# Plane sums of an expert layer: one operand of the VectorE add comes from PSUM

**Trace summary.** One profiled execution on the slowest core, in us unless ns is written; L12 is line 12 of the kernel. 1 busy time (PEld: TensorE's weight loads), 2 busy tenths in 40 slices (PEclk: granted clock), 3 DMA queues, 4 the chain that ended last, 5 costly groups with the idle time before them and its releaser, 6 DMA issues. The chain is left out here.

```text
span 373.5 us, 6632 instructions
## 1 busy us (share of the span) xinstructions
PE 322.7 (86%) x1884; PEld 226.0 (60%) x1884; DVE 252.2 (68%) x821; ACT 183.3 (49%) x478; POOL 239.6 (64%) x295
## 2 busy tenths in 40 slices
PE   2997999997587999588999999999999999896840
PEld 1885878887434556475777777777776666642310
DVE  4863576675878777836656898999898876400392
ACT  1661686766244897315555555555555544000164
POOL 3426487777514453377777787778778778783194
PEclk9998999999558999959999999999999999999695
DMA  8995123332339999823644999969596882678525
GB/s 235 322 419 217 56 71 110 103 126 72 99 44 289 401 406 403 347 57 112 189 123 137 351 377 339 317 212 319 153 366 133 307 305 40 165 154 245 209 58 166
DMA packets 49295, 79.89 MB, mean 214 GB/s; under 512 B 12912, under 2 KB 31856, under 8 KB 49264
## 3 DMA queue, kind: packets, MB, share of 16 engines
q1 hardware_dynamic: 42560, 69.74, 53.7%
q0 software_dynamic: 6336, 8.92, 10.4%
q10 hardware_dynamic: 368, 0.86, 0.7%
HBM read 43.59 MB, written 31.72 MB: 202 GB/s over the span
## 5 line engine op out<-in xcount | busy, mean ns | idle before, releaser
L674 POOL DMA_INDIRECT ffn_plane<-eo,place x64 | 80.2, 1254 | 20.1 <-issue 20.1
L654 POOL DMA_INDIRECT xg<-token_table,idx x64 | 65.7, 1026 | 28.0 <-issue 26.2
L1009 PEld LDWEIGHTS bank<-w_down,hid 128*128 128x128 f32 x512 | 59.6, 192 | 3.5 <-issue 1.4
L1009 PE MATMUL bank<-w_down,hid 128*128 128x128 f32 x512 | 59.8, 275 | 0.9 <-issue 0.9
L1690 DVE TENSOR_TENSOR hid<-gelu,bank 128x512 f32<-128x512 f32 x64 | 43.7, 685 | 25.1 <-ACT gelu L1247 14.3
L1247 ACT ACTIVATE gelu<-bank 128x512 f32<-128x512 f32 x64 | 38.4, 601 | 25.5 <-PE bank L987 20.7
L985 PE MATMUL bank<-xgT_hi,w_gu_hi 128*128 128x512 f16 x128 | 48.5, 379 | 1.5 <-DVE xgT_lo L1672 1.5
L986 PE MATMUL bank<-xgT_lo,w_gu_hi 128*128 128x512 f16 x128 | 48.5, 379 | 0.0
L987 PE MATMUL bank<-xgT_hi,w_gu_lo 128*128 128x512 f16 x128 | 48.5, 379 | 0.0
L1258 ACT ACTIVATE eo<-bank,weight 128x128 f32<-128x128 f32 x60 | 17.1, 368 | 42.2 <-PE bank L1009 42.2
L1295 ACT ACTIVATE xn<-bank,fin_less,fin_rstd 128x128 f32<-128x128 f32 x32 | 11.7, 465 | 40.0 <-POOL fin_less L699 40.0
(11 more groups left out here) (262 smaller groups left out, 710.9 us busy)
## 6 DMA issues: line engine op xcount, KB each, us to landing
ffn_plane<-hid SPq DMA_DIRECT2D x22, 1024.0 KB, 14.6
xT<-ffn_plane SPq DMA_DIRECT2D x20, 512.0 KB, 6.4
w_gu<-in_w_experts SPq DMA_DIRECT2D x16, 512.0 KB
early<-ffn_plane SPq DMA_DIRECT2D x16, 512.0 KB, 6.8
w_down<-in_w_experts SPq DMA_DIRECT2D x16, 256.0 KB
x_sb<-in_x SPq DMA_DIRECT2D x8, 256.0 KB, 4.9
xT_now<-xT SPq DMA_DIRECT2D x16, 128.0 KB, 2.0
token_table<-xr SPq DMA_DIRECT2D x16, 128.0 KB, 1.9
```

The lines of the kernel that those rows point to most:

```text
L654: nc.gpsimd.indirect_dma_start(out=xg[:, k, t, :], out_offset=None, in_=table[:, :], in_offset=bass.IndirectOffsetOnAxis(ap=idx[:, n, t:t ...
L674: nc.gpsimd.indirect_dma_start(out=planes[plane_of(n)][:, :], out_offset=bass.IndirectOffsetOnAxis(ap=place[:, n, t:t + 1], axis=0), in_=e ...
L1009: last = nc.tensor.matmul(made, hid[:, k, c, t * P:(t + 1) * P], w_down[:, k, c * P:(c + 1) * P], start=c == 0, stop=c == IC - 1)
```

**Starting point.**

| what | before |
|---|---|
| time, median of 3 (lowest to highest) | 371.61 us (371.12 to 372.24) |
| profiled execution: its own time, its span | 375.28 us, 373.5 us |
| busy: PE, DVE, ACT, POOL | 322.7, 252.2, 183.3, 239.6 us |
| scatter issues (L674 POOL) | 64, 80.2 us, mean 1254 ns |
| gather issues (L654 POOL) | 64, 65.7 us, mean 1026 ns |
| plane adds (L1649 DVE) | 64, 20.4 + 20.3 us, mean 691 and 686 ns |
| down products (L1009 PE) | 512, 59.8 us, mean 275 ns |
| busy from 280 to 290 us: PE, DVE, ACT, POOL | 10.00, 7.90, 5.39, 7.93 us |

**Reference program.**

```python
scores = jax.nn.softmax(logits, axis=-1).T
topk_weight, topk_idx = jax.lax.top_k(scores, C)          # E = 16, C = 512
xg = flat_x[topk_idx]
g = jnp.einsum('ecd,eid->eci', xg, Wg)
u = jnp.einsum('ecd,eid->eci', xg, Wu)
h = jax.nn.gelu(g, approximate=False) * u
eo = jnp.einsum('eci,edi->ecd', h, Wd) * topk_weight[..., None]
flat_out = jnp.zeros_like(flat_x).at[topk_idx.reshape(-1)].add(eo.reshape(-1, d))
return flat_out.reshape(b, s, d) + shared               # then layer norm, residual
```

**Change tried.** Both operands of a plane add lay in SBUF: `hsum` and the loaded plane `arrived`. Now ScalarE copies 512 columns (a unit, half of a loaded segment) from `arrived` into PSUM bank 7, and VectorE adds bank 7 to `hsum`. One bank serves all 64 units, so copy u + 1 waits for add u. Bank 7 is free for this because all down products go to bank 6, and so the down product of an expert waits for the scaling of the one before. Five units an expert are spread over five places of the two engines' loops; the last four come after expert 15.

```diff
+        UNITS = 8 * NEAR
+
+        def units_at(n, place):
+            if n == E:
+                return range(60, UNITS) if place == 0 else range(0)
+            return range(5 * (n - 4) + place, 5 * (n - 4) + place + 1) if n >= 4 else range(0)
+
+        def unit_tiles(u):
+            return slice(4 * (u % 8), 4 * (u % 8) + 4)
...
-                        sp.wait_ge(plane_added, 4 * (m - 2) + seg + 1)
+                        sp.wait_ge(unit_lifted, 8 * (m - 2) + 2 * seg + 2)
...
-                need(pe, eo_scaled, n - 1)
+                need(pe, eo_scaled, n)
                 tail = n == E - 1
                 for t in range(NS):
-                    made = bank[2 + t][:, 0:D] if tail else bank[6 + k][:, t * D:(t + 1) * D]
+                    made = bank[2 + t][:, 0:D] if tail else bank[6][:, t * D:(t + 1) * D]
...
-                if b % 2 == 0:
-                    pe.wait_ge(plane_added, 4 * (NEAR - 1) + b // 2 + 1)
+                pe.wait_ge(unit_added, 8 * (NEAR - 1) + b + 1)
...
-                    last = nc.scalar.activation(eo[:, k, t, :], bank[6 + n % 2][:, t * D:(t + 1) * D], ACT.Copy,
+                    last = nc.scalar.activation(eo[:, k, t, :], bank[6][:, t * D:(t + 1) * D], ACT.Copy,
...
+            def lift_units(n, place):
+
+                for u in units_at(n, place):
+                    m, seg = u // 8, u % 8 // 2
+                    act.wait_ge(plane_loaded[m % 2][seg], 16 * (m // 2 + 1))
+                    need(act, unit_added, u)
+                    nc.scalar.activation(bank[7][:, :].rearrange("p (t d) -> p t d", d=D),
+                                         arrived[m % 2][:, unit_tiles(u), :], ACT.Copy).then_inc(unit_lifted, 1)
+
             for n in range(E):
                 gelus(n, 0)
+                lift_units(n, 0)
                 if n + 1 < E:
                     weights_hi(n + 1)
+                lift_units(n, 1)
                 if n >= 1:
                     scale_out(n - 1)
                 gelus(n, 1)
+                lift_units(n, 2)
                 if n + 1 < E:
                     tokens_hi(n + 1)
                 gelus(n, 2)
                 gelus(n, 3)
+                lift_units(n, 3)
+                lift_units(n, 4)
+            lift_units(E, 0)
...
-            def add_plane(m, seg):
-
-                dve.wait_ge(plane_loaded[m % 2][seg], 16 * (m // 2 + 1))
-                if m >= 1:
-                    dve.wait_ge(plane_added, 4 * (m - 1) + seg + 1)
-                for t in (slice(8 * seg, 8 * seg + 4), slice(8 * seg + 4, 8 * seg + 8)):
-                    last = nc.vector.tensor_tensor(hsum[:, t, :], hsum[:, t, :], arrived[m % 2][:, t, :], ALU.add)
-                last.then_inc(plane_added, 1)
+            def add_units(n, place):
+
+                for u in units_at(n, place):
+                    dve.wait_ge(unit_lifted, u + 1)
+                    if u >= 8:
+                        dve.wait_ge(unit_added, u - 7)
+                    t = unit_tiles(u)
+                    nc.vector.tensor_tensor(hsum[:, t, :], hsum[:, t, :],
+                                            bank[7][:, :].rearrange("p (t d) -> p t d", d=D), ALU.add).then_inc(unit_added, 1)
...
-            def adds_of(n):
-
-                lo = 5 * (n - 4) // 2 + n % 2 if n >= 4 else 0
-                return range(lo, 4 * NEAR) if n == E else range(lo, lo + 3 - n % 2) if n >= 4 else range(0)
-
             dve.wait_ge(zeroed, 32 * NPL)
             dve.wait_ge(sh_out_copied, NG)
             for n in range(E + 1):
                 later = n + LOOKED
                 if n < E:
                     hidden(n, 0)
+                if n == E:
+                    scale_tail(E - 1)
+                add_units(n, 0)
                 if later < E:
                     start_slots(later)
                 if n + 1 < E:
                     weights_lo(n + 1)
-                if n == E:
-                    scale_tail(E - 1)
-                for q in adds_of(n)[0:2]:
-                    add_plane(q // 4, q % 4)
+                add_units(n, 1)
                 if n < E:
                     hidden(n, 1)
+                add_units(n, 2)
                 if n + 1 < E:
                     tokens_lo(n + 1)
                     keep_scores(n + 1)
                 if n < E:
                     hidden(n, 2)
                     hidden(n, 3)
+                add_units(n, 3)
                 if later < E:
                     index(later)
                     if later % PLACES == PLACES - 1:
                         places(later // PLACES)
-                for q in adds_of(n)[2:]:
-                    add_plane(q // 4, q % 4)
+                add_units(n, 4)
```

More of the change, by code:

```diff
@@ L328, in build @@
         plane_loaded = [[sem(f"plane_loaded{i}_{seg}") for seg in range(4)] for i in range(2)]
-        plane_added = sem("plane_added")
+        unit_lifted = sem("unit_lifted")
+        unit_added = sem("unit_added")
         late_loaded = [sem(f"late_loaded{seg}") for seg in range(4)]
```

**Outcome.** Faster: a run takes 1.5% less time than it did.

The changed kernel takes 367.76 us (median of 4 executions, 366.64 to 368.45), the kernel before 371.93 us (4 executions, 371.12 to 373.17): 4.17 us less. The comparison gives a ratio of 0.985 with a 95% interval from 0.981 to 0.990 (the quotient of the medians is 0.989): clear of noise, but less than 2%. The profiled executions took 368.45 us (span 366.7 us) and 375.28 us (span 373.5 us); why these lie further apart is told at the end.

A forecast was written before the change was run, and what follows sets the result against it. GpSimd was taken as the later of two full engines, its gain limited by expert 14's output: at most 5.1 us, less 1 us of TensorE time, 4 us off the end, giving 367.6 us, range 365.2 to 371.6.

The forecast's parts named there:

- The stretching by the adds: GpSimd issues beside VectorE's SBUF-to-SBUF adds, 209 to 314 us: about 7.5 us of lengthening, 5 us taken as gone.
- The bound: Scatter of expert 14 on GpSimd: can come forward by at most 320.0 - 314.9 = 5.1 us.
- The copies: 64 on ScalarE at about 0.6 us, 3 us an expert; 1 us of lost TensorE time allowed in all.
- A Gelu does come 1.3 us later: ScalarE: an expert's last copy waits for an add, delaying the next Gelu about 1.3 us, mostly covered by the down product.
- The way to a slower kernel: Copies and relay cost TensorE 0.6 us in each of 12 experts, 7 us: 373.6 us; chance of slower 0.17.
- The sum: End of the kernel: 5.1 us from expert 14's scatter, less 1 us of TensorE time, gives 4 us off.

**Why the prediction was right.**

The main cause of the measured 4.17 us is that GpSimd was held up while VectorE added two operands from SBUF, and no longer is with one of them in PSUM. GpSimd set the end before: from 190 us on it issued gathers and scatters with one pause of 0.87 us, and came 5 us late to the output of expert 14, the third from last that it scatters (12, 14, 13, 15). Its issues took 145.9 us before and 139.9 us after, with the same 128 instructions. With the operand put back into SBUF and all else of the change kept, they took 143.8 us and the kernel 0.994 of the time before (372.91 us beside 374.43 us); with the operand alone changed, in the old order and without copies, they took 139.3 us and the kernel 0.980 (365.62 us). An issue was stretched where it started while a VectorE instruction with both inputs in SBUF was under way, by about what was left of that one instruction, less 0.1 us: with 0.65 us left an issue of 0.97 us took 1.50 us.

The Trainium skill says in SBUF — State Buffer, section Who interferes with whom, that a VectorE instruction with at most one SBUF input, outside the two-port modes, doesn't contend with GpSimd, and one with two SBUF inputs contends with a GpSimd instruction that reads SBUF. The runs agree: issues of 0.96 to 0.98 us beside a block of adds with an operand in PSUM, up to 1.50 us beside one without. The same section of the Trainium skill infers that `tensor_tensor` spares the making of descriptors; here indirect gathers and scatters are stretched by it (a gather of 0.94 us to 1.33 us), and the measurement decides.

Point by point:

- The stretching by the adds was counted at 7.5 us and 5 us were taken as gone, since the weight remainders go on from SBUF to SBUF. GpSimd's issues fell by 6.0 us. By an estimate from the rows of both traces (0.97 us for a plain issue, 1.56 us for a scatter that adds to its plane) the adds had stretched issues by 6.6 us, all of it gone, while the remainders' share rose from 1.7 to 2.3 us. It wasn't foreseen that a third of the saving can be had by spreading the adds alone: with one operand back in SBUF the issues were 2.1 us shorter than before.
- The bound was right in kind, and it is what decided the size. The scatter of expert 14 was said to come forward by 5.1 us at most, because its output isn't ready sooner. It came forward by 4.39 us, and GpSimd then waited 2.09 us for that output, 1.79 us more than its usual gap. With adds and copies left out altogether the kernel still took 0.983 of the time before (367.44 us), and the last scatter started 20.19 us after expert 14's scaling began, as with the change (20.17 us).
- The bound left out a term: the scatter doesn't start when the scaling ends, but 0.81 us later (0.80 us in both kernels without copies). With an output that was ready at 314.94 before, it could come forward by 4.3 us and not by 5.1.
- The copies were charged with 1 us of TensorE time. They cost next to none: from the scaling of expert 1 to that of 13 it was 111.30 us against 111.18 us before, and the step from 13 to 14 took 9.33 us with copies and 9.19 us without. A Gelu does come 1.3 us later against the next scaling, as was said, but the down product of 3.73 us covers that. The relay through one bank makes ScalarE wait, 22.5 us in 28 waits, while TensorE stayed busy for all of each 10 us from 190 to 310 us. Expert 14's output was even ready 0.13 us earlier than before, since the step from 13 to 14 had held a wait of 0.59 us for rows that GpSimd gathered late.
- The way to a slower kernel, 0.6 us an expert lost by TensorE, didn't come about: it lost 0.12 us in all twelve.

The sum, 5.1 us less 1 us, gave 4 us off the end; the last scatter moved by 4.40 us, and 367.6 us met the measured 367.76 us. The mechanism and the path were right. That the number fits so closely is partly luck: the 1 us for TensorE wasn't lost, and it stood in for the 0.8 us between output and scatter that were left out.

**What to carry to other kernels.**

An engine whose instructions vary in length without a change in what they do (here 0.97 and 1.50 us) may be held up by another: lay its timeline beside the others' and look at what each long row overlaps. Where GpSimd issues indirect DMAs on the path that sets the end, as here, VectorE work with two SBUF operands beside it has a price that no busy share shows, and a copy into PSUM on a ScalarE with time to spare can buy it off. Before counting a saving whole, look for the next thing the freed engine will wait for; here that was one expert's output, for which GpSimd waited 2.09 us. And count the time from that output's end to the start of its scatter, 0.8 us here, which the forecast had left out.

**What had not been expected.**

The profiled executions of the kernels before and after have spans that differ by 6.8 us, 2.4 us more than the last scatter moved (4.40 us). That part lies behind it, in the sums of the last planes on TensorE. The final products of the kernel before by its timeline of PE (L1072 the plane before the last, L1079 the last):

```profile
338.41 3.70 PE L1072 MATMUL bank<-w_gu,ident 128*128 128x512 f32 x8 [1.67 <-DMA w_gu<-ffn_plane]
...
346.93 3.78 PE L1079 MATMUL bank<-hid,ident 128*128 128x512 f32 x4 [3.10 <-DMA hid<-ffn_plane]
...
355.06 3.60 PE L1079 MATMUL bank<-hid,ident 128*128 128x512 f32 x8
```

Of the changed kernel (L1082 and L1089):

```profile
336.32 3.60 PE L1082 MATMUL bank<-w_gu,ident 128*128 128x512 f32 x8
...
342.48 1.13 PE L1089 MATMUL bank<-hid,ident 128*128 128x512 f32 x2 [0.84 <-DMA hid<-ffn_plane]
...
348.16 3.60 PE L1089 MATMUL bank<-hid,ident 128*128 128x512 f32 x8
```

From the first product with the last plane to the end of the last one it is 358.66 - 346.93 = 11.73 us before and 351.76 - 342.48 = 9.28 us after. The windows of the two over that stretch show why (first the stretch and its length, then the busy time of PE, PEld, DVE, ACT and POOL, with the number of instructions; then PEclk, the granted clock as a share of the full one; the DMA share; GB/s). Before:

```profile
347.00:351.00 4.00, 4.00 (x5) 1.72 (x6) 1.70 (x11) 0.00 (x0) 0.37 (x1) 0.50 0.95 373
351.00:355.00 4.00, 4.00 (x8) 1.62 (x7) 2.06 (x16) 1.50 (x4) 1.12 (x3) 0.78 0.01 4
```

After:

```profile
342.50:346.50 4.00, 3.84 (x9) 1.57 (x10) 2.23 (x13) 0.00 (x0) 1.26 (x2) 1.00 0.98 379
346.50:350.50 4.00, 4.00 (x11) 1.84 (x10) 3.74 (x26) 1.50 (x4) 2.15 (x5) 1.00 0.02 6
```

Before, TensorE stood idle for 1.67 and 3.10 us, waiting for planes, and then ran at 0.50, its lower level of 1.2 GHz, from 347 to 351 us and for a part of the next 4 us. After, there was no wait for the plane before the last, the wait for the last one is 0.84 us, and the clock stays at 1.00. With the operand put back into SBUF TensorE waited 3.23 us there, and its window shows 0.57:

```profile
346.00:350.00 4.00, 3.67 (x5) 1.66 (x6) 1.48 (x10) 0.00 (x0) 0.00 (x0) 0.57 1.00 389
```

With the operand alone changed the wait was 0.68 us and the clock stayed at 1.00. So the earlier scatters can also keep TensorE's clock up at the end, worth 2.4 us in this pair of profiles. How often the timed executions have it is open: the profiled execution of before, at 375.28 us, is above all four that were timed (371.12 to 373.17 us), and the medians before and after differ by 4.17 us, no more than the last scatter moved.
